# Row payloads and weights from GpSimd to ScalarE, four gathered expert blocks, residual by identity matmuls, new orders

**Profile.** The page is one execution under the profiler, slowest core; times in us unless marked ns, Lnnn a source line. Parts: engine busy times, 40 slices in busy tenths (PEclk is TensorE's granted clock), DMA queues, the critical chain, the costliest instruction groups (busy, mean ns, idle before and its releaser), DMA issues.

```text
span 92.4 us, 1827 instructions
## 1 busy us (share of the span) xinstructions
PE 79.7 (86%) x627; PEld 75.2 (81%) x627; DVE 53.9 (58%) x199; ACT 31.3 (34%) x103; POOL 49.2 (53%) x49
## 2 busy tenths in 40 slices
PE   4999998699999998998696999638999999999900
PEld 4999896389998997997685989427999999999900
DVE  2029989839056878788868828831453876420550
ACT  0600002353335326374376903112344353541100
POOL 7002439009969992687878768006565587720000
PEclk9999999999999999999999589999999999999998
DMA  2871999999999999995101010055617201116305
GB/s 28 261 292 51 417 428 414 411 413 305 275 408 436 426 422 420 405 355 180 39 29 58 7 58 29 29 81 130 148 46 192 72 15 39 38 25 172 112 0 142
DMA packets 7483, 18.03 MB, mean 195 GB/s; under 512 B 1362, under 2 KB 4985, under 8 KB 6962
## 3 DMA queue, kind: packets, MB, share of 16 engines
q1 hardware_dynamic: 6096, 15.61, 47.6%
q0 software_dynamic: 736, 1.22, 4.2%
q10 hardware_dynamic: 642, 1.09, 3.6%
HBM read 10.08 MB, written 8.03 MB: 196 GB/s over the span
## 4 chain that ended last, share of the span: by engine, by line
PE 36%; POOL 16%; issue 15%; DVE 12%; DMA 12%; ACT 3%; SPq 1%; DVEq 1%; POOLq 1%
PE ps L1014 11%; POOL sent L449 7%; PE ps L1137 6%; PE ps L952 4%; DMA yb<-ybuf 4%; POOL pay L433 4%; DMA xs<-sent 3%; POOL ybuf L470 3%; DMA sent<-pay,slot 2%; PE ps L985 2%; DMA ybuf<-ys,xs 2%; PE ps L1144 2%; PE ps L964 2%; POOL rstd L409 2%; DVE xn L687 2%
## 5 line engine op out<-in xcount | busy, mean ns | idle before, releaser
L470 POOL DMA_INDIRECT ybuf<-ys,xs x13 | 13.0, 998 | 10.5 <-DVE ys L896 6.8
L1137 PE MATMUL ps<-xsT,expW 128*128 128x112 f32 x128 | 16.5, 275 | 0.1
L1137 PEld LDWEIGHTS ps<-xsT,expW 128*128 128x128 f32 x128 | 15.4, 192 | 0.4 <-issue 0.4
L449 POOL DMA_INDIRECT sent<-pay,slot x10 | 10.3, 1030 | 4.7 <-issue 4.4
L889 DVE TENSOR_TENSOR hidT<-sg,ps 128x224 f32<-128x224 f32 x17 | 6.6, 387 | 10.4 <-ACT sg L597 10.3
L1014 PE MATMUL ps<-prod,cst 128*80 128x128 f32 x100 | 12.0, 273 | 0.0
L1014 PEld LDWEIGHTS ps<-prod,cst 128*80 128x80 f32 x100 | 11.1, 151 | 0.0
L291 POOL TENSOR_TENSOR prod<-qT,kT 128x1280 f32<-128x1280 f32 x3 | 8.7, 2902 | 4.3 <-ACT qT L498 4.3
L1144 PE MATMUL ps<-expW,hidT 128*112 128x128 f32 x64 | 9.8, 276 | 0.8 <-DVE ys L896 0.7
L597 ACT ACTIVATE sg<-ps 128x224 f32<-128x224 f32 x17 | 6.1, 357 | 13.0 <-PE ps L1137 13.0
L952 PE MATMUL ps<-zeros 128*128 128x128 f32 x54 | 8.4, 323 | 1.6 <-DVE zeros L645 1.3
(11 more groups left out here) (147 smaller groups left out, 145.3 us busy)
## 6 DMA issues: line engine op xcount, KB each, us to landing
expW<-expert_w_dram SPq DMA_DIRECT2D x4, 1536.0 KB, 26.2
sent<-blank SPq DMA_DIRECT2D x1, 5502.0 KB, 18.9
xs<-sent SPq DMA_DIRECT2D x14, 57.3 KB, 2.1
cst<-table_dram ACTq DMA_DIRECT2D x1, 708.5 KB, 5.7
ybuf<-zeros SPq DMA_DIRECT2D x1, 640.0 KB, 30.8
iota<-toks_dram SPq DMA_DIRECT2D x1, 488.0 KB, 29.8
xw<-first_dram SPq DMA_DIRECT2D x1, 480.0 KB, 3.6
expO<-expert_w_dram SPq DMA_DIRECT2D x1, 384.0 KB
```

Source lines behind the costliest of these rows:

```text
L449: nc.gpsimd.indirect_dma_start(out=sent, out_offset=bass.IndirectOffsetOnAxis(ap=slot[:, t, j:j + 1], axis=0), in_=pay[:, j, t, :], in_off ...
L470: nc.gpsimd.indirect_dma_start(out=ybuf, out_offset=bass.IndirectOffsetOnAxis(ap=xs[0:SLOTS, e, D:D + 1].bitcast(U32), axis=0), in_=ys[0:S ...
L1137: last = mm(ps[:, GATE[b], c * SLOTS:(c + 1) * SLOTS], w[:, c * P:(c + 1) * P], xsT[:, r, :], start=True, stop=True)
```

**Starting point.**

| | before |
|---|---|
| median of 3 runs | 94.77 us (94.65 to 95.29) |
| profiled execution | 94.22 us, span of the trace 92.4 us |
| TensorE busy | 79.7 us (86%) |
| VectorE busy | 53.9 us (58%) |
| GpSimd busy | 49.2 us (53%) |
| ScalarE busy | 31.3 us (34%) |
| chain that ended last, by engine | PE 36%, POOL 16%, issue 15%, DVE 12%, DMA 12%, ACT 3% |

**Reference program.**

```python
# x: 64 sequences of 750x2 samples -> 10 overlapping patches of 256 values each: 640 tokens of 128 values
h = layernorm(patches @ tok_W + tok_b) * gamma + beta              # eps 1e-3
q, k, v = split(layernorm(h) @ in_proj_w.T + in_proj_b)            # 8 heads of 16
attn = softmax(q @ k.T / 4 - dist**2 / (2 * (t ** 2) ** 2))        # 10x10 a sequence and head
h = h + (attn @ v) @ out_proj_w.T + out_proj_b                     # the residual stream
x2 = layernorm(h)
top_vals, top_idx = top_k(x2 @ router_w.T, 2)                      # 16 experts
weights = softmax(top_vals)
for e in range(16):                                                # hidden width 256
    y = (silu(x2 @ gate_w[e]) * (x2 @ up_w[e])) @ down_w[e]
    out += weight_of(e)[:, None] * y                               # zero for tokens that did not choose e
return h + out
```

**Modification.** GpSimd keeps the scatters of the dispatch; the normalised rows, their twin and both weights are made by ScalarE, straight from the stream in PSUM. Four blocks instead of three are gathered on TensorE, and the results of two of them share a PSUM bank. The residual stream is added into the PSUM sums by five identity matmuls between the gathered blocks, in place of a VectorE addition at the end. The orders of the steps change on all engines; on GpSimd the products of tile 4 come ahead of the weighting of tile 1.

```diff
-NEAR = 3
+NEAR = 4
...
+        def result_ps(e):
+
+            n, c = (e // 2, e % 2) if e < NEAR else (e % 2, 0)
+            return ps[0:SLOTS, RESULT[n], c * D:(c + 1) * D]
...
-            def normalised(t):
-                pool.wait_ge(ln_ready, t + 1)
-                pool.wait_ge(h2_ready, t + 1)
-                nc.gpsimd.tensor_scalar(pay[:, :, t, 0:D], h2[:, t, :].unsqueeze(1).broadcast_to([P, TOPK, D]),
-                                        mv[:, t, 0:1], rstd[:, t:t + 1], ALU.subtract, ALU.mult).then_inc(x2_pool, 1)
-
-            def twin(t):
-                pool.wait_ge(x2_last, 1)
-                nc.gpsimd.tensor_copy(pay[:, 1, t, 0:D], pay[:, 0, t, 0:D]).then_inc(x2_pool, 1)
-
             def dispatch(t):
+                pool.wait_ge(slot_ready, t + 1)
+                pool.wait_ge(x2_ready, t + 1)
                 pool.wait_ge(w_ready, t + 1)
-                nc.gpsimd.tensor_tensor(pay[:, 1, t, D + 1:D + 2], ed[:, t:t + 1], pay[:, 0, t, D + 1:D + 2],
-                                        ALU.mult).then_inc(w1_made, 1)
-                pool.wait_ge(slot_ready, t + 1)
-                pool.wait_ge(x2_pool, t + 1)
...
             multiply(2)
             multiply(3)
             weigh(0)
+            multiply(4)
             weigh(1)
-            multiply(4)
-            normalised(0)
             pool.wait_ge(s_filled, 16)
-            dispatch(0)
-            for t in range(1, T - 1):
-                normalised(t)
+            for t in range(T):
                 dispatch(t)
-            twin(T - 1)
-            dispatch(T - 1)
 
...
             def deviation(t):
 
                 act.wait_ge(stats_ready, t + 1)
-                nc.scalar.activation(lnv[:, t:t + 1], mv[:, t, 1:2], ACT.Ln, bias=eps[:, :]).then_inc(al, 1)
-                act.wait_ge(al, 3 * t + 1)
+                ln = mark(nc.scalar.activation(lnv[:, t:t + 1], mv[:, t, 1:2], ACT.Ln, bias=eps[:, :]))
+                shift[t] = mark(nc.scalar.activation(negm[:, t:t + 1], mv[:, t, 0:1], ACT.Copy, scale=-1.0))
+                need(ln)
                 nc.scalar.activation(rstd[:, t:t + 1], lnv[:, t:t + 1], ACT.Exp, scale=-0.5).then_inc(ln_ready, 1)
+
+            def normalised(t):
+
+                act.wait_ge(ln_ready, t + 1)
+                need(shift[t])
+                need(mark(nc.scalar.activation(nmr[:, t:t + 1], negm[:, t:t + 1], ACT.Copy, scale=rstd[:, t:t + 1])))
+                nc.scalar.activation(pay[:, :, t, 0:D], stream_ps(t).unsqueeze(1).broadcast_to([P, TOPK, D]),
+                                     ACT.Identity, bias=nmr[:, t:t + 1], scale=rstd[:, t:t + 1]).then_inc(x2_ready, 1)
...
             def shares(t):
                 act.wait_ge(gap_ready, t + 1)
                 act.wait_ge(ln_ready, t + 1)
-                nc.scalar.activation(ed[:, t:t + 1], gap[:, t:t + 1], ACT.Exp,
-                                     scale=rstd[:, t:t + 1]).then_inc(al, 1)
-                act.wait_ge(al, 3 * t + 2)
-                nc.scalar.activation(ed1[:, t:t + 1], ed[:, t:t + 1], ACT.Ln, bias=ones[:, 0:1]).then_inc(al, 1)
-                act.wait_ge(al, 3 * t + 3)
-                nc.scalar.activation(pay[:, 0, t, D + 1:D + 2], ed1[:, t:t + 1], ACT.Exp, scale=-1.0).then_inc(w_ready, 1)
-
-            def last_normalised(t):
-                nc.scalar.activation(negm[:, :], mv[:, t, 0:1], ACT.Copy, scale=-1.0).then_inc(last, 1)
-                act.wait_ge(ln_ready, t + 1)
-                act.wait_ge(last, 1)
-                nc.scalar.activation(nmr[:, :], negm[:, :], ACT.Copy, scale=rstd[:, t:t + 1]).then_inc(last, 1)
-                act.wait_ge(last, 2)
-                nc.scalar.activation(pay[:, 0, t, 0:D], stream_ps(t), ACT.Identity,
-                                     bias=nmr[:, :], scale=rstd[:, t:t + 1]).then_inc(x2_last, 1)
+                need(mark(nc.scalar.activation(ed[:, t:t + 1], gap[:, t:t + 1], ACT.Exp, scale=rstd[:, t:t + 1])))
+                need(mark(nc.scalar.activation(ed1[:, t:t + 1], ed[:, t:t + 1], ACT.Ln, bias=ones[:, 0:1])))
+                need(mark(nc.scalar.activation(pay[:, 0, t, D + 1:D + 2], ed1[:, t:t + 1], ACT.Exp, scale=-1.0)))
+                nc.scalar.activation(pay[:, 1, t, D + 1:D + 2], pay[:, 0, t, D + 1:D + 2], ACT.Copy,
+                                     scale=ed[:, t:t + 1]).then_inc(w_ready, 1)
 
             take_scores(0)
             exponent(0)
...
             exponent(2)
             take_heads(0)
             take_scores(3)
-            exponent(3)
-            take_heads(1)
             deviation(0)
             residual(0)
+            exponent(3)
+            normalised(0)
+            take_heads(1)
             shares(0)
+            take_scores(4)
             deviation(1)
+            residual(1)
+            take_heads(2)
+            normalised(1)
+            exponent(4)
             shares(1)
-            residual(1)
-            take_scores(4)
-            take_heads(2)
-            exponent(4)
+            take_heads(3)
             deviation(2)
             residual(2)
+            normalised(2)
             shares(2)
-            take_heads(3)
             deviation(3)
-            residual(3)
             take_heads(4)
+            normalised(3)
             shares(3)
             deviation(4)
-            last_normalised(4)
+            normalised(4)
             shares(4)
+            residual(3)
             residual(4)
...
             def result(e):
 
                 landed(dve, e)
-                dve.wait_ge(y_ps, e + 1)
-                nc.vector.tensor_scalar(ys[0:SLOTS, e, :], ps[0:SLOTS, RESULT[e % 2], 0:D], xs[0:SLOTS, e, D + 1:D + 2], None,
+                dve.wait_ge(y_ps, e + 1 if e >= NEAR else 2 * (e // 2) + 2)
+                nc.vector.tensor_scalar(ys[0:SLOTS, e, :], result_ps(e), xs[0:SLOTS, e, D + 1:D + 2], None,
                                         ALU.mult).then_inc(y_ready, 1)
 
             def spread(n, e):
...
             gated(1, 1)
             over_rows()
             gated(2, 2)
+            dve.wait_ge(y_ps, 1)
+            gated(0, 3)
             for e in range(NEAR):
                 result(e)
...
-            dve.wait_ge(h2_ready, T)
             added = []
             for n, (a, b) in enumerate(HALVES):
                 dve.wait_ge(yb_in[n], 16)
-                need(mark(nc.vector.tensor_tensor(acc[:, a:b, :], yb[:, a:b, 0, :], yb[:, a:b, 1, :], ALU.add)))
-                added.append(mark(nc.vector.tensor_tensor(acc[:, a:b, :], acc[:, a:b, :], h2[:, a:b, :], ALU.add)))
+                added.append(mark(nc.vector.tensor_tensor(acc[:, a:b, :], yb[:, a:b, 0, :], yb[:, a:b, 1, :], ALU.add)))
...
             scores(3, 0, 5)
             sum_keys(0)
             scores(3, 5, S)
+            project(0)
             logits(0)
-            project(0)
             scores_T(3)
+            scores(4, 0, 5)
+            ranks(0)
             sum_keys(1)
-            ranks(0)
+            scores(4, 5, S)
             project(1)
             logits(1)
-            counts(0)
-            scores(4, 0, 5)
-            ranks(1)
-            scores(4, 5, S)
             sum_keys(2)
             scores_T(4)
+            counts(0)
+            ranks(1)
+            project(2)
+            logits(2)
+            sum_keys(3)
             counts(1)
-            logits(2)
-            project(2)
-            sum_keys(3)
-            ranks(2)
             logits(3)
             project(3)
+            ranks(2)
+            sum_keys(4)
             counts(2)
-            sum_keys(4)
             ranks(3)
+            keep_clock(3, COMBINED[1])
+            logits(4)
             project(4)
             counts(3)
-            logits(4)
-            ranks(4)
             gather(0, 0, 1)
             gather(0, 1, NEAR)
+            ranks(4)
+            gather(1, 0, 1)
+            gather(1, 1, NEAR)
+            gather(2, 0, 1)
+            gather(2, 1, NEAR)
+            gather(3, 0, 1)
+            gather(3, 1, NEAR)
             counts(4).then_inc(cnt_ps, 1)
-            for t in range(1, T):
-                last = gather(t, 0, 1)
-                if t == T - 1:
-                    last.then_inc(xg_ps, 1)
-                last = gather(t, 1, NEAR)
-            last.then_inc(xg_ps, 1)
+            gather(4, 0, 1).then_inc(xg_ps, 1)
+            gather(4, 1, NEAR).then_inc(xg_ps, 1)
+            pe.wait_ge(h2_ready, T)
...
             def block_down(e):
 
-                if 2 <= e < SENT + 2:
+                if NEAR <= e < NEAR + 2:
+                    pe.wait_ge(y_ready, 2 * (e - NEAR) + 2)
+                elif NEAR + 2 <= e < SENT + 2:
                     pe.wait_ge(y_ready, e - 1)
-                elif e >= 2:
+                elif e >= SENT + 2:
                     pe.wait_ge(yt_ready, e - 1 - SENT)
-                if e == 1:
+                if e == 2:
                     pe.wait_ge(xg_ready, 2)
-                down(e % 3, e % 2, weights(e), e)
```

(129 more changed lines are left out.)

**After the run.** Change in run time: -4.2%.

The changed kernel takes 91.23 us (median of 4 executions, 90.15 to 91.72) against 94.81 us (median of 4, 94.65 to 95.29) measured with it: ratio 0.9577, 95% interval 0.9481 to 0.9672, that is 3.6 us less. The profiled execution took 91.72 us, the longest of the four, and its first score matmul began 0.47 us later than in the profile before; stages are therefore also counted from that matmul. So counted, the changed kernel's trace is 3.0 us shorter (2.5 us between the spans of 92.4 and 89.9 us, and the late 0.47 us); the rest of the 3.6 us lies within what executions of one kernel differ by.

The account below looks back on a forecast made before the run. The prediction took GpSimd to bound the kernel up to about 58 us, then TensorE. TensorE ending near 84.6 instead of 87.8 us, less 0.4 us for frictions, gave a 2.8 us gain: 92.0 us, range 90.6 to 94.0.

Parts of the forecast that it names:

- the last scatter end: Dispatch on GpSimd: limited by tile 4's last weight at 52 us, scatters end at 54.5 us, some 3.3 us earlier.
- The new work on ScalarE: Routing on ScalarE: normalisation, twin copy and weight product taken from GpSimd add about 1.3 us a tile.
- The gathered blocks' start: On TensorE: about 0.8 us earlier, because only the last tile's gather is left behind the last positions.
- The fourth block and the identity matmuls: On TensorE before the scattered blocks: they (identity matmuls about 1.1 us) fill its former wait, ending about 61 us.
- TensorE's end: After about 61 us, one block fewer at 1.40 us each: 23.5 us more, ending near 84.6 instead of 87.8 us.
- The chain of result scatters: Kernel's end: result scatters, stores and reads end near 83 us, since the residual addition has left the chain.
- The way to the other side: ScalarE's 6 us more delay head copies and exponents; tile 4 ready 4 us later, 95.8 us; slower by over 1%: 0.08.

**Why the prediction was right, and where its reasons were not.**

**The main cause.** The rows and weights moved from GpSimd to ScalarE, together with the new orders up to the gather, make the gain; neither makes it alone. With both and nothing of the change behind the gather, the time is 0.9623 of the kernel before (0.9475 to 0.977), like the whole change's 0.9577 (0.9481 to 0.9672). The offload alone, in the old orders, gives 0.9966 (0.9875 to 1.0057). Everything but the offload gives 0.9854 (0.9783 to 0.9925), a third of the gain. In the traces the last scatter starts 3.16 us earlier, and TensorE's waits of 1.60 and 0.40 us for the first two loaded blocks are gone.

**Size and mechanism: right.** The prediction gave 92.0 us, with a gain of 2.8 us; measured were 91.23 us and 3.6 us. It had the last scatter end at 54.5 us, limited by the last tile's weight, instead of 57.8; the trace shows 54.63 us, after a wait of 0.85 us for that weight. An earlier weight would have gained only 0.55 us, because the first scatter began 2.23 us later than before and the ten then ran nearly back to back, which the prediction did not see: in VectorE's new order tile 0's slots are made 3.93 us later. The new work on ScalarE it put at 1.3 us a tile, some 6 us; ScalarE's busy time rose by 4.0 us. It had TensorE take 23.5 us from the second scattered block on and end near 84.6 us; it took 23.37 us (61.87 to 85.24) and ended at 85.24 us in an execution that began 0.47 us late.

**The gathered blocks' start: half of it missed.** The prediction had them start 0.8 us earlier. They started 1.27 us earlier by the trace's clock, and 1.74 us when counted from the first score matmul. What it did not see is in the windows of the kernel before: from about 50.6 to 53.6 us TensorE ran the gather at a granted clock of 0.50 (1.2 GHz). The copy of the first gathered rows waited 2.07 us for those matmuls; in the changed kernel, at the full clock, 1.01 us. The gather's order and width changed too, so not all of that 1.06 us is the clock's. A better measure is the gather of the same three blocks at the full clock: with three gathered blocks in the changed kernel eight of its matmuls took 1.44 us, where sixteen took 3.96 us in the kernel before, so as an estimate the lower clock cost that stretch about 1.1 us. The Trainium skill, on the page "TensorE: Matmul & The Clock Gate", Part 1, gives a table of two states of the clock gate, 1.2 and 2.4 GHz, and says that activity releases the throttle. The rows agree as to the two levels, 0.50 and 1.00. In the kernel before the fall followed a stretch with waits of 1.21 and 0.79 us, and in the changed kernel TensorE's longest wait there was 0.49 us. The mean granted clock was 0.951 to 0.982 in the twenty executions of the kernel before on the two chips, and 0.991 to 1.000 in the twenty of the changed kernel, of its variants with three gathered blocks, without clock-keeping matmuls and with the rows back on GpSimd, and of its half up to the gather. The clock alone is not the main cause: with the rows back on GpSimd it stayed full, and two thirds of the gain were lost. By the rows its cost was hidden in the kernel before, where TensorE waited 1.60 us behind the gathered blocks for rows that GpSimd scattered; it could count only once the scatters ended earlier. This is read from the rows, and no run changes the clock alone.

**The added clock-keeping matmuls: no part in it.** Three matmuls on zeros (six instructions, 0.91 us) stand in the new order, at 46.51 us. Without them the clock was still 1.00 throughout the gather and the time 0.9589 of the kernel before (0.9487 to 0.9692).

**The fourth block and the identity matmuls: wrong reason.** The prediction used them to fill the time in which TensorE had waited, until the loaded rows landed at 61 us. But that wait was already gone once the scatters ended earlier. With three gathered blocks the time is 0.9549 (0.9472 to 0.9626), and from the gathered blocks to the second scattered one TensorE's only stop is 0.34 us for a copy. With three blocks, no identity matmuls and the residual added by VectorE it is 0.9623. The change held two remedies for one wait, and the first was enough. The forecast of TensorE's end hardly depends on the second: a fourth gathered block moves work ahead of the loaded blocks and takes none away.

**The chain of result scatters: too early.** It was to end near 83 us. The read back landed at 85.45 us, partly because the last result scatter took 3.84 us to land where it took 2.17 us before. Why is open: without the clock-keeping matmuls, in a kernel otherwise the same, the read began 2.17 us after that scatter. The read back came 0.21 us after TensorE's end, and the chain that ended last runs through it. So it cost that execution at most the 0.57 us from TensorE's end to VectorE's last additions (0.41 us in the kernel before).

**The way to the other side: real.** The prediction named as its strongest rival that ScalarE's extra work delays the copies of the heads, and put it at 95.8 us. That is what the old orders do: with the offload alone TensorE stood idle 2.06 us for the copy of tile 3's heads, GpSimd waited 3.45 us for a payload, and the time was 0.9966 of the kernel before. Moving that one copy back behind tile 2's rows in the changed kernel gave a median of 93.72 us against 94.08 us of the kernel before on that chip: 91.72 us in the one execution whose clock stayed full, 93.18 to 94.80 us in the other three. In the profiled one the copy began at 43.87 us, though its input was complete at 41.85 us. The Trainium skill says on the page "PSUM — Partial Sum Buffer", under "Engine vs sequencer instructions", that ScalarE's queue is strictly first in, first out. The rows agree: the copy starts just as the weight ahead of it in the list ends, 2.02 us after its input. The prediction gave this outcome a low chance (0.08 for slower by over 1%) without saying what prevents it. In good part that is the place of this one copy, `take_heads(3)`, in the list.

**What stays open.** How much the clock alone cost the kernel before was not measured by itself; nor which of the other moved steps are needed, nor whether the offload with this one copy moved would do. The changed kernel and its variants without the clock-keeping matmuls, with three gathered blocks, and with the change up to the gather alone differ by less than their intervals, so whether the fourth block or the identity matmuls cost something is not settled.

**What to carry to other kernels.**

Work taken off one engine goes into another engine's ordered list: read from the timeline which of that engine's steps others wait for, and put the new work behind them, or the gain can be lost as a whole (0.9966 in the old orders against 0.9623 in the new ones here). Where one change holds two remedies for the same wait, count the wait once, and price the second at what the first leaves. A row whose durations are well above those of its like (2.19 us against 1.28 here) is a reason to look at the granted clock of that stretch before costing it.

**What the runs showed that was not expected.**

With one copy moved back on ScalarE, a wait of 2.07 us on TensorE cost more than itself in the profiled execution. The ten transposes behind it took 2.00 us instead of 1.28, and the three matmuls on zeros 1.54 instead of 0.91, at a granted clock that was 0.50 for most of both. It does not always come to that: in one of the four executions of that kernel the clock stayed at 1.00. One-column operations on ScalarE cost 0.19 to 0.30 us each: the eight of them that a tile needs for its normalisation and weights, some 2 us by their durations, take more of the engine than the 0.57 us of the rows themselves.
